# Two transformer layers on one core: layer 1's first data loaded inside layer 0, the end of its projections reordered, and 640 keys cut as 384 and 256

### Which function is being tuned?

```python
xn = layernorm(x)
s = attention0(xn)               # mixes the 16 head positions of each token, no tokens
g = silu(moe(xn))                # 3 experts, two of them chosen per sequence
x = x + s * g                    # x1, layer 0's output
xn = layernorm(x)
q, k, v = rope(xn @ Wq.T), rope(xn @ Wk.T), xn @ Wv.T     # 32 query heads, 8 key heads of 16
scores = causal(q @ k.T / 4)     # 1024 x 1024 per head
s = (softmax(scores) @ v) @ Wo.T
w = scale[g_idx] * (nibbles - zero[g_idx])                # weights packed in 4 bits
g = silu(silu(xn @ w_gate) * (xn @ w_up) @ w_down)
x = x + s * g
```

### Which lines change?

Layer 0 places its tiles by hand, so that the places of layer 1's first tokens (0 to 8 KB per partition) and of its projection weights (123.5 to 135.5 KB) come free before layer 0 ends. Layer 0's queue loads both there, after the store of its third piece, and keeps the identity matrix for layer 1. The last store of x1 is waited for in layer 1 (ahead of reload(2)) and no more at layer 0's end. Layer 1's other first loads go through SyncE's queue instead of ScalarE's, and the mask and fixed rows later. The six weight tiles are turned into six banks in place of two, and ScalarE rounds them ahead of the normalization. At the end of the projections the sixth piece of quantized weights is loaded, gets its rows and is made one projection earlier, the last values are turned in bank 2 in place of 4, TensorE's three waits ahead of the quantized products are gone, and the waits for the stored queries are put where their places in SBUF are written again (hs, hh and hl changed places for that). In the maximum pass 640 keys are taken as 384 and 256.

```diff
+def place(nc, name, shape, dt, at):
+
+    return nc.alloc_sbuf_tensor_at(name, shape, dt, offset=BASE + int(at * 1024))
+
+
+class Shared:
+
+
+    def __init__(self, nc, ctx):
+        self.ident = place(nc, "ident", [P, P], F32, 203.5)
+        self.xb = place(nc, "xb1", [P, 2, TPC, E], F32, 0)
+        self.wqkv = place(nc, "wqkv", [P, QKT // P, E], F32, 123.5)
+        self.x1_stored, self.x_in, self.w_in = (ctx.enter_context(nc.semaphore("d_" + n)) for n in ("x1_stored", "xin0", "w_in"))
...
+        free = [[8, 123.5], [139.5, 171.5], [179.5, 203.5], [204, 207.75]]
+
         def sb(name, shape, dt=F32):
-            return ctx.enter_context(nc.sbuf_tensor(name, shape, dt))
+
+            size = math.ceil(math.prod(shape[1:]) / 8) / 32
+            room = next(r for r in free if r[1] - r[0] >= size)
+            room[0] += size
+            return place(nc, name, shape, dt, room[0] - size)
...
+        wst = [place(nc, f"wst{u}", [P, KT, E], F32, at) for u, at in enumerate((0, 123.5, 131.5))]
+        xb = [place(nc, "xb_first", [P, TPC, E], F32, 171.5), sb("xb_second", [P, TPC, E]), sb("xb_third", [P, TPC, E])]
...
-        xout = [sem(f"xout{u}") for u in range(UB)]
+        xout = [shared.x1_stored] + [sem(f"xout{u}") for u in range(1, UB)]
...
-            sp.wait_ge(xout[0], 32)
+                if c == 2:
+                    sp.wait_ge(w1_ready, SL * B)
+                    sp.dma_start(shared.xb[:, 0], x1v[:, 0]).then_inc(shared.x_in, 16)
+                    sp.wait_ge(w2_ready, SL * B)
+                    Wq1, Wk1, Wv1 = next_qkv
+                    sp.dma_start(shared.wqkv[:, 0:KT], Wq1.rearrange("(o p) e -> p o e", p=P)).then_inc(shared.w_in, 16)
+                    sp.dma_start(shared.wqkv[:, KT], Wk1).then_inc(shared.w_in, 16)
+                    sp.dma_start(shared.wqkv[:, KT + 1], Wv1).then_inc(shared.w_in, 16)
...
-ITEMS = [(h, q, at, min(CH, (q + 1) * P - at)) for h in range(HG) for q in range(QB) for at in range(0, (q + 1) * P, CH)]
+
+
+def pieces_of_keys(q):
+
+    keys = (q + 1) * P
+    cut = CH - P if keys == CH + P else CH
+    return [(at, min(cut, keys - at)) for at in range(0, keys, cut)]
+
+
+ITEMS = [(h, q, at, w) for h in range(HG) for q in range(QB) for at, w in pieces_of_keys(q)]
...
-        hs = place("hs", [P, 2, CH], F32, 189)
-        hh, hl = place("hh", [P, 2, CH], F32R, 193), place("hl", [P, 2, CH], F32R, 197)
...
+        hs = place(nc, "hs", [P, 2, CH], F32, 193)
+        hh, hl = place(nc, "hh", [P, 2, CH], F32R, 199), place(nc, "hl", [P, 2, CH], F32R, 189)
...
-        MADE = {(1, 2): 0, (2, 0): 1, (2, 2): 2, (3, 0): 3, (3, 1): 4, (3, 3): 5}
-        ROWS = {(1, 2): 0, (2, 1): 1, (2, 3): 2, (3, 1): 3, (3, 2): 4, (3, 4): 5}
-        LOADS = {(1, 3): (2,), (2, 3): (3, 4), (3, 1): (5,)}
+        MADE = {(1, 2): 0, (2, 0): 1, (2, 2): 2, (3, 0): 3, (3, 1): 4, (3, 2): 5}
+        ROWS = {(1, 2): 0, (2, 1): 1, (2, 3): 2, (3, 1): 3, (3, 2): 4, (3, 3): 5}
+        LOADS = {(1, 3): (2,), (2, 3): (3, 4), (3, 0): (5,)}
 
         def turn_bank(t):
             return bank[:, t % 2]
 
         def value_bank(c):
-            return bank[:, 0 if c < CHUNKS - 1 else 4]
+            return bank[:, 0 if c < CHUNKS - 1 else 2]
...
-            sp.dma_start(xb[:, 0], x1v[:, 0]).then_inc(xin[0], 16)
-            sp.dma_start(wqkv[:, 0:KT], Wq.rearrange("(o p) e -> p o e", p=P)).then_inc(w_in, 16)
-            sp.dma_start(wqkv[:, KT], Wk).then_inc(w_in, 16)
-            sp.dma_start(wqkv[:, KT + 1], Wv).then_inc(w_in, 16)
             sp.dma_start(xb[:, 1], x1v[:, 1]).then_inc(xin[1], 16)
+            sp.dma_start(rotate[:, :], rotate_d).then_inc(rotate_in, 16)
+            sp.dma_start(cos[:, :], cos_d).then_inc(table_in, 16)
+            sp.dma_start(sin[:, :], sin_d).then_inc(table_in, 16)
+            small = lambda to, a: sp.dma_start(to, a).then_inc(s_in, 16)
+            flat_gu = lambda a, n: a.rearrange("g f -> (g f)").rearrange("(p c) -> p c", p=n)
+            small(sg[:, :], flat_gu(sc_gu, P))
+            small(zg[:, :], flat_gu(qz_gu, ZR))
+            small(sdn, sc_d)
+            small(zdp[:, :], qz_d)
+            small(shift[:, :], shift_d)
+            small(row[:, :], row_d)
+            small(lane_shift[:, :], lane_shift_d)
+            small(idx[:, 0:IG], gi_gu.rearrange("(p c) -> p c", p=P))
+            small(idx[0:IR, IG:], gi_d.rearrange("(p c) -> p c", p=IR))
...
+            sp.wait_ge(shared.x1_stored, 32)
             reload(2)
             keep_small_arrays()
+            sp.dma_start(mask[:, :], mask_d).then_inc(const_in, 16)
+            sp.dma_start(fixed[:, :, :], fixed_d).then_inc(const_in, 16)
...
-            normalize(0, range(TPC))
             for o in range(OT):
                 act.wait_ge(w_tp, o + 1)
-                act.activation(wth[:, :, o * P:o * P + P], bank[:, 2 + o % 2].rearrange("p (k q) -> p k q", k=KT),
+                act.activation(wth[:, :, o * P:o * P + P], bank[:, 2 + o].rearrange("p (k q) -> p k q", k=KT),
                                ACT.Copy).then_inc(w_hi, 1)
+            normalize(0, range(TPC))
             high_parts(0, range(TPC))
...
-            act.wait_ge(q_free, CHUNKS * ROT)
+            act.wait_ge(q_free, CHUNKS * ROT - 2)
 
             def body(s, b):
                 for u in range(2):
@@ -1339,6 +1368,8 @@
                         k, v, rows = tile(s, b, u, n), slot(s, u, n), FW[STEPS[s][n]]
                         act.wait_ge(f1_ps, k + 1)
                         act.wait_ge(hl_ready, k + 1)
+                        if s == 0 and n == 1:
+                            act.wait_ge(q_free, CHUNKS * ROT - 1)
...
-            dve.sem_inc(h_ready, 2)
+            dve.sem_inc(h_ready, 1)
             dve.sem_inc(hl_ready, 2)
             dve.sem_inc(w_ready, 1)
-            dve.sem_inc(acc_ready, 1)
...
+                if s == 0:
+                    dve.wait_ge(q_free, CHUNKS * ROT)
...
+            dve.drain().then_inc(h_ready, 1)
+            dve.sem_inc(acc_ready, 1)
...
-                if o >= 2:
-                    pe.wait_ge(w_lo, o - 1)
                 for k in range(KT):
-                    mm = pe.transpose(bank[:, 2 + o % 2, k * P:k * P + P], wqkv[:, o, k * P:k * P + P], ident[:, :])
+                    mm = pe.transpose(bank[:, 2 + o, k * P:k * P + P], wqkv[:, o, k * P:k * P + P], ident[:, :])
...
-                if c == CHUNKS - 1:
-                    pe.wait_ge(rope_ready, CHUNKS * ROT + 1)
...
-            pe.wait_ge(qf_ready, CHUNKS * OT + 2)
-            pe.wait_ge(rope_ready, CHUNKS * ROT + 2)
-            pe.wait_ge(v_ready, CHUNKS + 1)
```

More of the change, by code:

```diff
@@ L1 @@
+import math
 from contextlib import ExitStack
@@ L58, in layer0 @@
         w2h, w2l = sb("w2h", [P, SL, KT, E], F32R), sb("w2l", [P, SL, KT, E], F32R)
-        wst = sb("wst", [P, WB, KT, E])
-        w3h, w3l = sb("w3h", [P, KT, QKV], F32R), sb("w3l", [P, KT, QKV], F32R)
+        wst = [place(nc, f"wst{u}", [P, KT, E], F32, at) for u, at in enumerate((0, 123.5, 131.5))]
+        xb = [place(nc, "xb_first", [P, TPC, E], F32, 171.5), sb("xb_second", [P, TPC, E]), sb("xb_third", [P, TPC, E])]
+        xth, xtl = sb("xth", [P, KT, CH], F32R), sb("xtl", [P, KT, CH], F32R)
+        moe = sb("moe", [P, TPC, E])
+        pa, pb = sb("pa", [P, D, D, HKV]), sb("pb", [P, D, HKV, D])
+        w3h, w3l = sb("w3h", [P, KT, QKV], F32R), sb("w3l", [P, KT, QKV], F32R)
+        qkv = sb("qkv", [P, TPC, QKV])
+        ah, al = sb("ah", [P, AB, CH], F32R), sb("al", [P, AB, CH], F32R)
+        xn = sb("xn", [P, 2, E])
+        t0 = sb("t0", [P, 2, CH])
+        bias_row = sb("bias_row", [P, B, QKV])
         b2r = sb("b2r", [BR, E], F32R)
         b2on = sb("b2on", [BR, B, SL, P], F32R)
+        s_sb = sb("s_sb", [P, TPC, D, HKV])
+        sc, at = sb("sc", [P, D, D]), sb("at", [P, D, D])
+        so = sb("so", [P, D, HKV])
+        ident, ones = shared.ident, sb("ones", [P, P])
+        stats, mean_var = sb("stats", [P, TILES, 6]), sb("mean_var", [P, TILES, 2])
         b1_sb, b1m = sb("b1_sb", [P, EXPERTS, KT]), sb("b1m", [P, B, SL, 2, KT])
-        ident, ones = sb("ident", [P, P]), sb("ones", [P, P])
-        mean_var, stats = sb("mean_var", [P, TILES, 2]), sb("stats", [P, TILES, 6])
         nmean, rstd, nmr = sb("nmean", [P, TILES]), sb("rstd", [P, TILES]), sb("nmr", [P, TILES])
@@ L98, in layer0 @@
         b2f = t0[0:BR, 0]
-        qst, w3f = wst[:, WB - 1], flat(wst[:, 1])[:, 0:KT * QKV].rearrange("p (k q) -> p k q", k=KT)
+        qst, w3f = wst[WB - 1][:, :, :], flat(wst[1][:, :, :])[:, 0:KT * QKV].rearrange("p (k q) -> p k q", k=KT)
         pa_row = pa[:, :, :, :].rearrange("p a b c -> p (a b c)")
@@ L128, in piece @@
         def piece(c):
-            return (xb[:, 0], xb[:, 1], xb[:, 2], moe[:, :, :])[c]
+            return (xb[0][:, :, :], xb[1][:, :, :], xb[2][:, :, :], moe[:, :, :])[c]
         def piece_in(c):
@@ L152, in _ @@
             for c in range(2):
-                sp.dma_start(xb[:, c], xv[:, c]).then_inc(xin[c], 16)
```

(94 more changed lines are left out.)

65 lines of the change are left out of this document (10 added, 55 removed).

### What does the profiler show before the change?

One profiled execution on the slowest core, in us unless ns is written; L12 is line 12 of the kernel. 1 busy time (PEld: TensorE's weight loads), 2 busy tenths in 40 slices (PEclk: granted clock), 3 DMA queues, 4 the chain that ended last, 5 costly groups with the idle time before them and its releaser, 6 DMA issues.

```text
span 1468.2 us, 19974 instructions
## 1 busy us (share of the span) xinstructions
PE 1337.5 (91%) x6642; PEld 924.9 (63%) x6642; DVE 1058.9 (72%) x2495; ACT 618.0 (42%) x859; POOL 334.9 (23%) x387
## 2 busy tenths in 40 slices
PE   3788988992998899999999998999999999999998
PEld 2557676772765677777777764555555555555467
DVE  6887978684787555555555476888888888888557
ACT  4633755452442111111111111666666666666662
POOL 2653667361332000000000000222112222212221
PEclk9978998995999899999999995999999999999999
DMA  6101200005344100000000050111122132231002
GB/s 213 63 24 63 72 16 29 0 29 184 96 124 135 53 27 27 25 22 22 22 13 12 5 97 0 34 34 34 34 44 56 34 90 62 63 68 29 2 29 86
DMA packets 45165, 76.11 MB, mean 52 GB/s; under 512 B 9556, under 2 KB 16804, under 8 KB 45076
## 3 DMA queue, kind: packets, MB, share of 16 engines
q1 hardware_dynamic: 43086, 73.36, 18.1%
q10 hardware_dynamic: 1990, 1.62, 0.4%
HBM read 55.67 MB, written 19.01 MB: 51 GB/s over the span
## 4 chain that ended last, share of the span: by engine, by line
PE 63%; DVE 6%; ACT 2%; issue 2%; DVEq 1%; ACTq 1%; DMA 0%; POOL 0%; SPq 0%; POOLq 0%
PE d_bank L1835 12%; PE d_bank L37 10%; PE d_bank L1875 10%; PE d_bank L1859 9%; PE d_bank L39 9%; PE d_bank L38 9%; PE d_bank L1883 1%; DVE mx_first L1595 1%; DVEq L1598 1%; DVE hl L1451 1%; DVE d_bank L1592 1%; PE d_bank L1704 1%; DVE hs L1448 1%; PE d_bank L1814 1%; ACT hh L1350 1%
## 5 line engine op out<-in xcount | busy, mean ns | idle before, releaser
L1386 ACT ACTIVATE prob<-d_bank 128x1024 f32<-128x1024 f32 (+3 forms) x384 | 302.3, 811 | 212.8 <-PE d_bank L1859 209.2
L1592 DVE CUSTOM_DVE_ANT_0 d_bank<-d_bank,mask 128x128 f32<-128x128 f32 (+3 forms) x512 | 246.2, 504 | 43.4 <-PE d_bank L1835 35.8
L1835 PE MATMUL d_bank<-kst,qst 96*128 96x512 f32 (+3 forms) x768 | 264.4, 386 | 5.4 <-DVE mx_first L1595 3.2
L1835 PEld LDWEIGHTS d_bank<-kst,qst 96*128 96x128 f32 x768 | 145.4, 194 | 145.1 <-DVE mx L1592 51.7
L1859 PE MATMUL d_bank<-qst,kst 98*128 98x512 f32 (+3 forms) x768 | 210.7, 357 | 0.5 <-ACT prob L1386 0.5
L1251 POOL TENSOR_SCALAR_AFFINE_SELECT prob<-prob 128x256 f32<-128x256 f32 x256 | 103.9, 406 | 449.9 <-ACT prob L1386 448.4
L1595 DVE TENSOR_REDUCE mx_first<-d_bank 128x1 f32<-128x512 f32 x256 | 176.3, 689 | 27.0 <-PE d_bank L1835 19.7
L1875 PE MATMUL d_bank<-prob,vst 128*32 128x512 f32 (+3 forms) x1536 | 164.5, 500 | 1.1 <-POOL prob L1251 1.1
L1342 ACT ACTIVATE hs<-d_bank 128x512 f32<-128x512 f32 (+1 forms) x44 | 26.3, 598 | 304.1 <-PE d_bank L39 304.1
L37 PE MATMUL d_bank<-xtl,wgh 128*128 (+1 forms) x352 | 141.3, 402 | 11.0 <-DVE v_all L1537 11.0
L1859 PEld LDWEIGHTS d_bank<-qst,kst 98*128 98x128 f32 x768 | 130.0, 192 | 19.0 <-ACT prob L1386 8.2
(11 more groups left out here) (256 smaller groups left out, 2419.1 us busy)
## 6 DMA issues: line engine op xcount, KB each, us to landing
wst<-L_ffn_w SPq DMA_DIRECT2D x8, 1024.0 KB, 6.9
qst<-q_scr SPq DMA_DIRECT2D x32, 256.0 KB, 4.8
qw<-L_ffn_qweight_gu SPq DMA_DIRECT2D x40, 128.0 KB, 2.6
xb<-L_attn_x SPq DMA_DIRECT2D x4, 1024.0 KB, 6.7
x_d<-xb SPq DMA_DIRECT2D x4, 1024.0 KB, 4.3
xb<-x_d SPq DMA_DIRECT2D x4, 1024.0 KB, 6.7
q_scr<-qh SPq DMA_DIRECT2D x16, 256.0 KB
q_scr<-ql SPq DMA_DIRECT2D x16, 256.0 KB
```

Of the source, the lines that this page charges most:

```text
L1386: act.activation(prob[:, c // 2 % 2, c % 2 * 2:c % 2 * 2 + 2, lo:], score_bank[c % 2][:, :, lo:], ACT.Exp, scale=D ** -0.5).then_inc(exp_d ...
L1592: dve.tensor_tensor_reduce(sc, sc, mask[:, CH - w:CH], 1.0, LEAST, ALU.add, ALU.max, mx[:, u, h % 2, h // 2, q:q + 1]).then_inc(spare_free, 1)
L1835: pe.matmul(spare_bank(number)[:, 0:w], qst[u][0:M_ROW, h // 2, q * P:q * P + P], kst[u][0:M_ROW, h % 2, at:at + w], start=True, stop=True ...
```

### How long did it take before?

| | before |
|---|---|
| median of three runs | 1476.67 us |
| the profiled execution's own time; its span | 1469.95 us; 1468.2 us |
| busy over the span: TensorE, VectorE, ScalarE, GpSimd | 1337.5, 1058.9, 618.0, 334.9 us |
| 342 to 372 us (layers' border): TensorE busy, its granted clock | 8.37 us, 0.57 |
| 372 to 410, 410 to 455, 455 to 484 us (projections): TensorE busy | 36.27, 44.04, 17.98 us |
| 845 to 1400 us (most of attention): TensorE busy, VectorE busy | 534.22, 452.08 us |
| masked maximum (L1592) of 256, 384, 512 keys, mean of one | 435, 565, 710 ns |
| score matmul (L1835) of 128, 256, 384, 512 keys, mean of one | 295, 352, 397, 423 ns |
| 860 to 1420 us, TensorE's weight load of L1835 waiting for L1595 | 46.7 us in 81 waits |
| the same, waiting for L1592 | 51.0 us in 85 waits |

### What was expected?

Where the change acts, two handovers, not TensorE or its matmuls, were taken to bound the kernel. 15 us (layers' border) + 9.5 (projections' end) + 1 (maximum pass) = 25.5 us, from 1476.67 to 1451 us, range 1442 to 1460.

### Did it help?

Faster: a run takes 1.7% less time than it did.

| | before | after |
|---|---|---|
| median | 1473.89 us (1469.97 to 1478.86, 4 runs) | 1449.88 us (1447.45 to 1450.46, 4 runs) |
| ratio, 95% interval | | 0.9829 (0.9806 to 0.9853) |
| span of the profiled execution | 1468.2 us | 1445.7 us |
| TensorE, VectorE busy | 1337.5, 1058.9 us | 1333.2, 1059.5 us |

The medians differ by 24.0 us, the spans by 22.5 us. The busy times of the engines hardly change; what went is mostly waiting.

A forecast was written before the change was run, and what follows sets the result against it.

The forecast's parts named there:

- 15 us at the layers' border: From layer 0 to layer 1: weights turned at about 343, first projection at 357 instead of 371.99, 15 us earlier.
- 9.5 us at the end of the projections: Before the first gate matmul: it starts at 473, 11 us earlier; 1 to 2 us are given back, leaving 9.5 us.
- 1 us in the maximum pass: VectorE's maxima of 640 keys: the pieces' sum is even, but smoother turns of the banks may give 1 us.
- the work from the first turn of a weight to the first projection, 14.1 us, stays: At layer 1's start: the 14.1 us of successive work on TensorE, ScalarE and VectorE (357.89 to 371.99) stay.
- ScalarE and VectorE give back 1 to 2 us: At the projections' end: both engines still wait for the last stores, which takes 1 to 2 us off 11 us.
- The estimate of 555 ns for 384 keys without mask: Maximum pass: VectorE's larger piece takes about 555 ns, beside 435 ns for the other; before, 689 plus 307 ns.
- The way to the slower side, one more wait of 0.58 us for each of 64 pairs: Maximum pass: even pieces break TensorE's and VectorE's alternation, costing 37 us, ending at 1488 us; slower was given 0.02.

### Why was the prediction right, and the term that was mis-sized?

The forecast was 1451 us as 15 us at the layers' border, 9.5 us at the end of the projections and 1 us in the maximum pass. The kernel takes 1449.88 us. The traces split the 22.5 us between their spans as 13.6 at the border, 5.4 at the end of the projections, 2.9 behind it, and 0.7 by which layer 0's last store was issued sooner, which is within the spread of one and the same kernel (2.9 us).

- **The main cause is that layer 1's first tokens and projection weights lie in SBUF when layer 0 ends.** With their loads issued in layer 1 again and all else kept, the kernel took 1460.82 us, and the first projection came 10.8 us later after layer 0's last store. With only the wait for that last store put back it took 1453.79 us, and the first projection came 3.8 us later. Added up they are 14.6 of the 15.8 us that vanished between the last store of x1 and the first projection (29.91 us before, 14.11 after).
- **The step "the work from the first turn of a weight to the first projection, 14.1 us, stays" was a little too long, and one cost was left out.** The work took 12.4 us (343.08 to 355.49), so 15.8 us were won from the last store and not 15. But TensorE came to the projections at half clock (granted 0.50 in 355 to 358 us, 1.00 ahead of them before). The first projection took 5.21 us to ScalarE's copy in place of 3.01, which cost 2.2 us. What is left is 13.6 us.
- **The step that failed in size is "ScalarE and VectorE give back 1 to 2 us" at the end of the projections.** The first matmul of the quantized gate product did start 10.8 us sooner relative to the projections (its wait fell from 11.02 to 0.22 us), as forecast. By ScalarE's activation of the third gate product (its third silu) 5.4 us were given back. TensorE stands 2.47 us for the values and 2.50 us ahead of the next rows of scales. By the trace both come from the order in SyncE's queue (only the second was tried by a run of its own): the buffer for the last keys is freed only behind the issue of the last queries' store (ScalarE waits 2.13 us for it), and the scales are loaded only behind the last stores of keys (467.27). The stretch of matmuls at half clock behind the second wait (0.50 in 473 to 476 us) is no loss beside the kernel before, which had one behind its 11.02 us (matmuls of 0.63 us from 484.26 to 486.40).
- With the end of the projections put back as before, the kernel took 1456.06 us and its end came 4.8 us later after the last store of layer 0, not 9.5. When the rows of scales were loaded earlier, the 2.50 us went, but the next quantized weights still had to wait until the last stores had landed, and a wait of 4.29 us appeared one product later. TensorE was 0.6 us later at its end, the matmuls at half clock behind it cost 2.6 us more, and the kernel's end came 3.5 us later.
- **The maximum pass was worth about 2.9 us by the traces and not 1.** The estimate of 555 ns for 384 keys without mask is met (554 ns), and the pieces' sum fell only from 998 to 987 ns, 0.7 us for 64 pairs. With 640 keys cut as 512 and 128 again the end came 2.6 us later after layer 0's last store. The rest of the gain is waiting: in 450 us of attention TensorE's weight loads waited 80.8 us for maxima in place of 83.4 (31.6 in place of 39.7 for those without mask, but 49.2 in place of 43.7 for masked ones).
- **The way to the slower side, one more wait of 0.58 us for each of 64 pairs, did not come:** those waits were 139 in that window in place of 141.
- The total came out closer than its terms, and that is luck in part. The forecast's 25.5 us stand against 21.8 us behind the last store in the traces: 1.4 us too much at the border, 4.1 us too much at the end of the projections and 1.9 us too little in the maximum pass. The medians show 24.0 us, and the kernel before was itself 2.8 us faster over all its runs (1473.89 us) than in the three that the forecast began from.

Leaving out the wait for the last store is safe only because the wait was moved and not dropped: layer 1's queue waits for it before it loads the third and the last piece of x1. The Trainium skill (DMA: Bandwidth & Descriptors, "Two DMAs through the same engine are not ordered") says that nothing but the first transfer's semaphore orders a load behind the store that it reads. No run here shows what happens without it.

### What carries over to other kernels?

Where one stage hands over to the next through DRAM, place the next stage's first inputs where the stage before frees its memory early, load them there, and move the wait for the last store to the one who reads it: here 14.6 us of 29.91 between the last store and the first projection. When a wait of 11 us is taken away, follow the same chain two or three waits further before counting the gain: a queue that works in order gave half of it back, as it frees a buffer and loads the next rows only behind the stores that stand ahead of them. Moving one small load within it showed the next wait, for the stores' landing, and made matters worse (the end came 3.5 us later). And compare experiments from an event just ahead of the change, not by whole spans.

### What did the runs show of the hardware that was not expected?

- TensorE's granted clock can fall between two stages though it works in both. It was 1.00 in 349 to 352 us and 0.50 in 355 to 358, after TensorE had been busy 1.31 us in 349 to 352 and 1.41 us in 352 to 355, and matmuls of 512 columns took 0.63 us in place of 0.39. In the kernel before TensorE was busy 1.24 us in 369 to 372, and its projections ran at 1.00 behind that. Every kernel with the new border came to its first projection at 0.50, the one with the late loads too (368 to 371 us).
- Whether the clock falls in a wait of 2.5 us is not settled by the wait: behind the 2.47 us for the values it stayed at 1.00 in the kernel after (467 to 470 us) and was 0.50 in the run with 512 and 128 keys (475 to 478 us), which has the same wait of 2.48 us.
- An unchanged layer 0 ended its last store's issue anywhere from 341.38 to 349.08 us in seven profiled executions of the new layer 0 (one of them without its early loads, one with the wait at its end), and at 341.38 and 344.25 in two of the very same kernel, while the 1104 us behind it agreed within 0.03 us in these two. Why is open, and so is whether layer 0 of the kernel before spreads as much, as only one of its executions was profiled (342.08). Differences of 3 us between kernels can only be read behind such a point.
